# Four graph layers on one Trainium2 core: attention probabilities scaled on GpSimd instead of outputs scaled on VectorE

## The chip, the cores and the metric

The kernel runs on one core of one Trainium2 chip. The metric is the device time of one execution in microseconds; for the kernel before it is 1346.93 us, the median of three runs (1345.33 to 1346.96).

## The reference

A batch of 32 graphs of 256 nodes with 256 features each goes through four layers. Each ends in a sum with its own input and a layer normalisation. All layers share one adjacency matrix of 256 x 256, which is also the attention mask.

```python
def attention(h, adj, Wq, bq, Wk, bk, Wv, bv, Wo, bo):        # layers 1 and 3
    q, k, v = split_heads(h @ Wq.T + bq), ...                  # 8 heads of 32
    scores = einsum('bhqd,bhkd->bhqk', q, k) / sqrt(32)
    scores = where(adj == 0, -inf, scores)
    attn = softmax(scores, axis=-1)
    out = einsum('bhqk,bhkd->bhqd', attn, v)
    return merge_heads(out) @ Wo.T + bo
x = layernorm(x + message_passing(x))      # layer 0: degrees, adj @ (x W)
x = layernorm(x + attention(x))            # layer 1
x = layernorm(x + graph_attention(x))      # layer 2: one head, scores from two vectors
x = layernorm(x + attention(x))            # layer 3
```

The change is in layers 1 and 3.

## The kernel before, in words

The activations of all 32 graphs stay in SBUF (`x_res`). Five engine programs run side by side, each an in-order queue, and meet at semaphores: TensorE (PE), ScalarE (ACT), VectorE (DVE), GpSimd (POOL) and SyncE, which issues the loads and stores. In each layer every engine runs one `step(g)` per graph: six steps written out, a hardware loop that holds two steps in one turn, and the last steps written out again. One such step is called a round here. There is no planner: what an engine does in a round, and in which order, is the order of the calls in its `step`. A round mixes three graphs: g itself (`now`), the next (`after`), whose projections are made, and the one before (`before`), whose output is finished. The layer behind starts its first steps while the last graphs of an attention layer still drain (`OPENED_AFTER`).

In an attention round, a graph takes this way.

- TensorE transposes x (line 402; ScalarE makes the high part, line 410, VectorE the low part, line 415). The projections q, k and v and the output projection multiply in three passes, high x high, high x low, low x high (`three_pass`, line 238), twelve matmuls each.
- TensorE makes the scores of four heads at once, in four tiles of 32 rows (`scores`, line 733). VectorE adds the mask and takes the row minimum of the negated, scaled scores, one instruction per half head, and writes the masked scores to SBUF (`masked_max`, line 959). ScalarE applies the exponential in place, with the row sums as accumulator output (`exps`, line 879).
- TensorE transposes a head's probabilities by four 128x128 matmuls with the identity into one PSUM bank, `BANK_PT` (`transpose_probs`, line 753). All heads share this bank, so head h + 1 can be transposed only when head h has been copied out: even heads by VectorE (`pt_even`, line 969), odd heads by ScalarE (`pt_odd`, line 889).
- TensorE multiplies four heads' transposed probabilities with v, in tiles of 32 columns (`pv`, line 770). The result is the transposed output of four heads, not yet divided by the row sums.
- The division: VectorE takes the reciprocal of the sixteen sums (`recip_sums`, line 974), GpSimd spreads them over the columns of each head, times a factor that is zero in rows without any neighbour (`recip_rows`, line 663), TensorE transposes that (`transpose_recip`, line 789), ScalarE copies it (line 895), and VectorE multiplies the outputs with it (`normalize_o`, line 980). ScalarE then makes the high part (`o_high`, line 901) and GpSimd the low part (`o_low`, line 671) for the output projection.
- VectorE adds the residual (`y_sum`, line 1005; GpSimd had added the bias to x, line 494) and takes mean and variance (lines 433, 441), GpSimd makes the inverse deviation (lines 448, 452) and normalises (line 460), and SyncE stores.

The order of TensorE's round before is: transposes of head 0, second weighted sum of the graph before, head 1, reciprocals, second scores, head 2, k, head 3, v, head 4, first weighted sum, head 5, x, first scores of the next graph, head 6, output projection, head 7, q. These lines hold the rule of the shared bank:

```python
def transpose_probs(g, h):
    pe.wait_ge(S["exp_ready"], g.count(H, h + 1))
    ...
    elif h % 2:
        pe.wait_ge(S["pt_even"], g.count(H // 2, (h + 1) // 2))
    ...
    else:
        wait(pe, S["pt_odd"], g.count(H // 2, h // 2))
```

The last graph of a layer used a second bank for its heads 3, 5 and 7.

## Time and profile before

The profiled execution took 1347.01 us; its span from the first instruction to the last is 1344.7 us.

| Engine | busy us | share of the span | instructions |
|---|---|---|---|
| PE | 1288.6 | 96% | 11768 |
| PE weight loads | 1085.5 | 81% | 11768 |
| DVE | 1041.5 | 77% | 3847 |
| ACT | 1053.6 | 78% | 3187 |
| POOL | 580.3 | 43% | 906 |

| Chain that ended last, by engine | PE | DVE | issue | ACT | DMA | DVEq | POOL |
|---|---|---|---|---|---|---|---|
| share of the span | 84% | 7% | 4% | 2% | 1% | 1% | 1% |

"Busy" is the time in which at least one instruction of the engine ran; matmuls overlap and their ends are modelled, so a busy PE may still be waiting a little. The chain is followed back from the last instruction, at each step to what released it. "Issue" is time in which an engine waited for nothing that the profile shows. The two attention layers lie at about 186 to 678 us and 852 to 1345 us; the rest are the preparation and layers 0 and 2.

### The profile page before, as it was taken

Reading aid. Unit: us, or ns where it says so; the run is one execution under the profiler, and the core shown is the slowest. Engines: PE = TensorE matmul, PEld = TensorE weight load, DVE = VectorE, ACT = ScalarE, POOL = GpSimd, SP = SyncE. Lnnn points to the kernel's source line nnn. Section 1 sums busy time; section 2 is a strip of 40 time slices with the busy share of each in tenths; the row PEclk is TensorE's granted clock in tenths of the full one; section 3 lists DMA queues with packets and bytes.
Section 4 is the critical chain, followed back from the end, with each engine's and each line's share of the span. In section 5 each row is a group of like instructions: output and inputs, shape, how many; then the busy total and the mean of one; then the engine's idle time right before and its main releaser. Section 6 shows DMA issues by size and latency. Waiting matters only on the chain.

```text
span 1344.7 us, 39558 instructions
## 1 busy us (share of the span) xinstructions
PE 1288.6 (96%) x11768; PEld 1085.5 (81%) x11768; DVE 1041.5 (77%) x3847; ACT 1053.6 (78%) x3187; POOL 580.3 (43%) x906
## 2 busy tenths in 40 slices
PE   5999989999999999999899998899999999999996
PEld 4888877888888888888589887688888888888884
DVE  5788857787878787878689998578787778777875
ACT  3444458888888888888767877588888888888885
POOL 3555523454445444544413333234444444444453
PEclk8999989999999999999999999899999999999998
DMA  4233210101010101010022222101001100110000
GB/s 145 95 117 117 102 71 25 41 33 39 31 39 31 39 31 39 31 39 25 33 95 109 94 109 87 40 33 41 33 31 39 39 31 33 38 39 31 36 21 32
DMA packets 50744, 71.83 MB, mean 53 GB/s; under 512 B 6000, under 2 KB 26096, under 8 KB 50672
## 3 DMA queue, kind: packets, MB, share of 16 engines
q1 hardware_dynamic: 50672, 70.93, 14.7%
q8 instruction: 37, 0.61, 0.2%
q14 instruction: 35, 0.29, 0.1%
HBM read 12.20 MB, written 8.39 MB: 15 GB/s over the span
## 4 chain that ended last, share of the span: by engine, by line
PE 84%; DVE 7%; issue 4%; ACT 2%; DMA 1%; DVEq 1%; POOL 1%; SPq 0%; POOLq 0%; ACTq 0%
PE ps L238 38%; PE ps L753 19%; PE ps L733 10%; PE ps L770 9%; PE ps L402 3%; PE ps L789 2%; PE ps L1123 2%; DVE probs L1205 1%; DVE stats L433 1%; DVE probs_t L1262 1%; ACT probs L879 1%; DVE probs_t L1216 1%; DMA x_res<-in_L_gnn_Wo 0%; PE ps L288 0%; DVE mean_var L441 0%
## 5 line engine op out<-in xcount | busy, mean ns | idle before, releaser
L879 ACT ACTIVATE probs<-probs,neg_max 128x256 f32<-128x256 f32 x1024 | 509.5, 502 | 34.4 <-DVE neg_max L959 34.2
L959 DVE CUSTOM_DVE_ANT_0 probs<-ps,mask 128x256 f32<-128x256 f32 x1024 | 367.9, 416 | 12.4 <-PE ps L733 10.5
L753 PE MATMUL ps<-ident,probs 128*128 128x128 f32 x2048 | 322.8, 280 | 11.9 <-ACT probs L879 6.1
L753 PEld LDWEIGHTS ps<-ident,probs 128*128 128x128 f32 x2048 | 225.4, 141 | 109.8 <-issue 60.5
L663 POOL TENSOR_SCALAR recip_rep<-recip,defined 128x256 f32<-128x256 f32 x128 | 59.6, 476 | 374.1 <-DVE recip L974 374.1
L889 ACT ACTIVATE probs_t<-ps 128x512 f32<-128x512 f32 x256 | 153.0, 598 | 79.7 <-PE ps L753 79.7
L879 ACT ACTIVATION_READ_ACCUMULATOR probs<-probs,neg_max 128x1 f32 x1024 | 197.3, 193 | 0.0
L969 DVE COPY probs_t<-ps 128x512 f32<-128x512 f32 x256 | 175.5, 685 | 7.6 <-PE ps L753 5.4
L415 DVE TENSOR_TENSOR xt_l<-ps,xt_h 128x512 fp32r<-128x512 f32 x96 | 66.0, 688 | 135.0 <-ACT xt_h L410 135.0
L448 POOL TENSOR_SCALAR var_eps<-mean_var 128x2 f32<-128x2 f32 x128 | 24.5, 191 | 312.9 <-DVE mean_var L441 312.9
L460 POOL TENSOR_SCALAR y_out<-y_sb,mean_var,rstd 128x256 f32<-128x256 f32 x124 | 150.8, 1221 | 16.2 <-POOL rstd L452 16.2
L733 PE MATMUL ps<-k_sb,q_sb 32*128 32x256 f32 x2048 | 149.8, 407 | 4.2 <-DVE probs_t L1262 2.2
L770 PE MATMUL ps<-probs_t,v_sb 128*32 128x256 f32 x2048 | 137.0, 385 | 0.0
L733 PEld LDWEIGHTS ps<-k_sb,q_sb 32*128 32x128 f32 x2048 | 94.0, 187 | 29.0 <-issue 21.2
L452 POOL TENSOR_TENSOR rstd<-var_eps,minus_half 128x2 f32<-128x2 f32 x128 | 90.8, 710 | 10.8 <-POOL var_eps L448 0.3
L980 DVE TENSOR_TENSOR o_t<-ps,recip_t 128x512 f32<-128x512 f32 x64 | 44.2, 691 | 62.6 <-ACT recip_t L895 46.6
L494 POOL TENSOR_TENSOR x_res<-x_in,bias_o 128x256 f32 (+1 forms) x128 | 91.7, 737 | 0.0
L770 PEld LDWEIGHTS ps<-probs_t,v_sb 128*32 128x32 f32 x2048 | 53.4, 109 | 43.4 <-issue 21.3
L959 DVE DVE_READ_ACCUMULATOR2_ANT neg_max<- 128x1 f32 x1024 | 85.0, 83 | 0.0
L671 POOL TENSOR_TENSOR o_t_l<-o_t,o_t_h 128x512 fp32r<-128x512 f32 x62 | 80.4, 1297 | 8.5 <-ACT o_t_h L901 8.5
L402 PE MATMUL ps<-ident,x_in 128*128 128x128 f32 x512 | 78.5, 277 | 5.2 <-POOLq L277 1.9
L410 ACT ACTIVATE xt_h<-ps 128x512 fp32r<-128x512 f32 x96 | 57.1, 594 | 25.8 <-PE ps L402 25.1
(183 smaller groups left out, 3387.1 us busy)
## 6 DMA issues: line engine op xcount, KB each, us to landing
x_res<-y_out SPq DMA_DIRECT2D x96, 256.0 KB, 2.3
x_in<-x_res SPq DMA_DIRECT2D x96, 256.0 KB, 2.3
x_in<-in_x SPq DMA_DIRECT2D x32, 256.0 KB, 2.7
out_y<-y_out SPq DMA_DIRECT2D x32, 256.0 KB, 2.1
x_res<-in_L_gnn_W SPq DMA_DIRECT2D x3, 256.0 KB, 4.1
x_res<-in_L_gnn_Wq SPq DMA_DIRECT2D x2, 256.0 KB, 5.0
x_res<-in_L_gnn_Wk SPq DMA_DIRECT2D x2, 256.0 KB, 5.2
x_res<-in_L_gnn_Wv SPq DMA_DIRECT2D x2, 256.0 KB, 5.5
```

Source lines behind the costliest of these rows:

```text
L238: last = nc.tensor.matmul(pe_out, st[a], mv[b], start=(i == 0), stop=(i == n - 1))
L402: last = nc.tensor.transpose(ps[:, BANK_X, dt * N + nt * P:dt * N + (nt + 1) * P], x_in[:, g.par, nt * D + dt * P:nt * D + (dt + 1) * P], ...
L452: nc.gpsimd.tensor_tensor(rstd[:], var_eps[:], minus_half[:], ALU.pow).then_inc(self.s["rstd_ready"], 1)
L460: last = nc.gpsimd.tensor_scalar(y_out[:, g.par, nt * D:(nt + 1) * D], self.y(g)[:, nt, :], mean_var[:, nt, 0:1], rstd[:, nt:nt + 1], ALU. ...
L494: last = nc.gpsimd.tensor_tensor(self.x_of(g, slice(nt, nt + 1)), x_in[:, g.par, s], const[nt], ALU.add)
L733: last = nc.tensor.matmul(ps[:, BANK_S + a, qt * N:(qt + 1) * N], q_sb[head, g.par, ot, qt * P:(qt + 1) * P], k_sb[head, g.par, ot, :], st ...
L753: last = nc.tensor.transpose(ps[:, bank, kt * N + qt * P:kt * N + (qt + 1) * P], probs[:, h, qt, kt * P:(kt + 1) * P], ident[:])
L770: last = nc.tensor.matmul(ps[a * DH:(a + 1) * DH, BANK_O, ot * N:(ot + 1) * N], v_sb[:, g.par, kt, h * DH:(h + 1) * DH], probs_t[:, h, kt ...
L879: last = nc.scalar.activation(probs[:, h, qt, :], probs[:, h, qt, :], ACT.Exp, bias=neg_max[:, g.par, j:j + 1], scale=-1.0, accum_out=sums ...
L889: nc.scalar.activation(probs_t[:, h, :], ps[:, self.probs_bank(g, h), :], ACT.Copy).then_inc(S["pt_odd"], 1)
L959: last = nc.vector.tensor_tensor_reduce(probs[:, h, qt, :], ps[:, BANK_S + h % HG, qt * N:(qt + 1) * N], mask[:, qt, :], -SCALE, HIGHEST, ...
L969: nc.vector.tensor_copy(probs_t[:, h, :], ps[:, BANK_PT, :]).then_inc(S["pt_even"], 1)
```

## The change

Each head's probabilities are now divided by their row sums before they are transposed. VectorE takes the reciprocals in five small instructions per graph, each behind the exponentials it needs; GpSimd multiplies the probabilities in place, two instructions per head; TensorE's transposes wait for that (`scaled`) and no longer for the exponentials. The transposed reciprocals, their copy and the multiplication of the outputs are gone. The high and low parts are made straight from PSUM, the low part now by VectorE. The factor for rows without neighbours has moved into `y_sum`, which becomes two fused instructions. Heads 6 and 7 of a graph are transposed in the next round, and the calls in the rounds of all engines stand in another order. The second bank for the last graph is gone. In the diff below, unchanged helper code, the removed functions' bodies and waits that are only renamed are cut.

```diff
-        recip = sb("recip", [P, 2 * H])
-        recip_rep = sb("recip_rep", [P, NT, D])
-        recip_t = sb("recip_t", [P, DT, N])
+        recip = sb("recip", [P, 2, 2 * H])
...
 # gpsimd
-                def recip_rows(g):
...
-                def o_low(g):
...
+                def scale(g, h):
+                    pool.wait_ge(S["recip_ready"], g.count(5, (h + 1) // 2 + 1))
+                    part(pool)
+                    for qt in range(NT):
+                        j = NT * h + qt
+                        last = nc.gpsimd.tensor_scalar(probs[:, h, qt, :], probs[:, h, qt, :],
+                                                       recip[:, g.par, j:j + 1], 1.0, ALU.mult, ALU.mult)
+                    last.then_inc(S["scaled"], 1)
+                def normalize_tile(g, nt):
...
                 def step(g):
-                    if g.has(-1):
-                        recip_rows(g + -1)
-                    if g.has(1):
-                        self.pool_residual(pool, g + 1, [bias_o[self.L][:]] * NT)
+                    now, after, older = g.has(0), g.has(1), g.has(-2) and not g.is_number(B + 1)
+                    if g.is_number(0):
+                        scale(g, 0)
                     if g.has(-2):
                         self.pool_rstd(pool, g + -2)
-                    if g.has(-2) and not g.is_number(B + 1):
-                        self.pool_normalize(pool, g + -2)
-                    if g.has(-1) and not g.is_number(B):
-                        o_low(g + -1)
+                    if after:
+                        self.pool_residual(pool, g + 1, [bias_o[self.L][:]] * NT)
+                    if now:
+                        scale(g, 1)
+                        scale(g, 2)
+                    if older:
+                        normalize_tile(g + -2, 0)
+                    if now:
+                        scale(g, 3)
+                        scale(g, 4)
+                    if older:
+                        normalize_tile(g + -2, 1)
+                    if now:
+                        scale(g, 5)
+                        scale(g, 6)
+                        scale(g, 7)
+                    if after and not g.is_number(-1):
+                        scale(g + 1, 0)
 # tensor
                 def transpose_probs(g, h):
-                    pe.wait_ge(S["exp_ready"], g.count(H, h + 1))
...
+                    pe.wait_ge(S["scaled"], g.count(H, h + 1))
+                    if h % 2:
                         pe.wait_ge(S["pt_even"], g.count(H // 2, (h + 1) // 2))
...
-                def transpose_recip(g):
...
```

TensorE's round after the change, in order (g - 1 is the graph before, g + 1 the next): q(g + 1), head 6 (g - 1), k(g + 1), head 7 (g - 1), second scores (g), head 0 (g), second weighted sum (g - 1), head 1, v(g + 1), head 2, first half of the output projection (g - 1), x (g + 2), head 3, first scores (g + 1), head 4, second half of the output projection (g - 1), first weighted sum (g), head 5.

```diff
 # scalar
                 def o_high(g):
-                    act.wait_ge(S["o_ready"], g.count(1, 1))
+                    act.wait_ge(S["pv_done"], g.count(2, 2))
                     wait(act, S["y_ps"], g.count())
-                    nc.scalar.activation(o_parts[HIGH][:], o_t[:], ACT.Copy).then_inc(S["o_high"], 1)
+                    nc.scalar.activation(o_parts[HIGH][:].rearrange("p t n -> p (t n)"), ps[:, BANK_O, :], ACT.Copy
+                                         ).then_inc(S["o_high"], 1)
```

ScalarE's round after, in order: `pt_odd` 5 (g - 1), q copy (g + 1), exponential 2, `pt_odd` 7 (g - 1), exponentials 3 and 4, `o_high` (g - 1), `pt_odd` 1, exponential 5, v copy (g + 1), exponential 6, x high (g + 2), `pt_odd` 3, exponential 7, exponentials 0 and 1 (g + 1).

```diff
 # vector
+                def recip_sums(g, h, n):
+                    dve.wait_ge(S["exp_ready"], g.count(H, h + n))
+                    j = slice(NT * h, NT * (h + n))
+                    nc.vector.reciprocal(recip[:, g.par, j], sums[:, g.par, j]).then_inc(S["recip_ready"], 1)
+                def o_low(g):
                     dve.wait_ge(S["o_high"], g.count(1, 1))
+                    nc.vector.tensor_tensor(o_parts[LOW][:].rearrange("p t n -> p (t n)"), ps[:, BANK_O, :],
                                             o_parts[HIGH][:].bitcast(F32).rearrange("p t n -> p (t n)"),
                                             ALU.subtract).then_inc(S["o_low"], 1)
...
                     wait(dve, S["out_ready"], g.count())
-                    nc.vector.tensor_tensor(y_sb[:].rearrange("p t d -> p (t d)"), ps[:, BANK_PROJ, :],
-                                            self.x_of(g), ALU.add).then_inc(S["y_summed"], 1)
+                    for nt in range(NT):
+                        last = nc.vector.scalar_tensor_tensor(
+                            out=y_sb[:, nt, :], in0=ps[:, BANK_PROJ, nt * D:(nt + 1) * D],
+                            scalar=defined[:, nt:nt + 1], in1=self.x_of(g, slice(nt, nt + 1)),
+                            op0=ALU.mult, op1=ALU.add)
+                    last.then_inc(S["y_summed"], 1)
```

VectorE's round after, in order: `y_sum` and statistics (g - 2), maximum 2, `pt_even` 6 (g - 1), maximum 3, k copy (g + 1), reciprocal of heads 1 and 2, maximum 4, `pt_even` 0, maximum 5, reciprocal of heads 3 and 4, `o_low` (g - 1), maximum 6, `pt_even` 2, maximum 7, reciprocal of heads 5 and 6, x low (g + 2), maximum 0 (g + 1), `pt_even` 4, reciprocal of head 7, maximum 1 (g + 1), reciprocal of head 0 (g + 1).

## Rows read from the trace of the kernel before

**Rows 1.** Windows: length, PE, PEld, DVE, ACT, POOL busy, clock, DMA share, GB/s

```profile
400.00:500.00 100.00, 100.00 (x1025) 82.24 (x1027) 78.16 (x303) 88.57 (x283) 46.73 (x60) 1.00 0.10 37
```

**Rows 2.** Source view of the reciprocal L974, between 250 and 650 us

```profile
L974 DVE RECIPROCAL recip<-sums x26: 241/243/245, 263.5 to 636.3; 128x16 f32<-128x16 f32 x26
```

**Rows 3.** The chain of waits, 400 to 430 us (start, us, what)

```profile
402.13 0.43 PE ps L789 x4
```

**Rows 4.** Timeline of weight loads, one round (start, us, engine, line, idle before)

```profile
401.48 0.42 PEld L753 LDWEIGHTS ps<-ident,probs 128*128 128x128 f32 x4 [0.41 <-DVE probs_t L969]
401.86 0.47 PEld L789 LDWEIGHTS ps<-ident,recip_rep 128*128 128x128 f32 x4
402.50 0.74 PEld L733 LDWEIGHTS ps<-k_sb,q_sb 32*128 32x128 f32 x16 [0.17 <-issue]
403.57 0.42 PEld L753 LDWEIGHTS ps<-ident,probs 128*128 128x128 f32 x4 [0.33 <-issue]
405.41 0.46 PEld L753 LDWEIGHTS ps<-ident,probs 128*128 128x128 f32 x4
407.91 0.59 PEld L770 LDWEIGHTS ps<-probs_t,v_sb 128*32 128x32 f32 x16 [0.17 <-issue]
408.91 0.42 PEld L753 LDWEIGHTS ps<-ident,probs 128*128 128x128 f32 x4 [0.41 <-DVE probs_t L969]
```

**Rows 5.** Timeline, transpose behind a weighted sum, no copy waited for

```profile
874.21 0.42 PEld L753 LDWEIGHTS ps<-ident,probs 128*128 128x128 f32 x4 [0.41 <-issue]
```

**Rows 6.** Timeline, VectorE waiting for a scores stage

```profile
1314.38 1.15 PE L733 MATMUL ps<-k_sb,q_sb 32*128 32x256 f32 x16
1315.78 0.43 DVE L959 CUSTOM_DVE_ANT_0 probs<-ps,mask 128x256 f32<-128x256 f32 x1 [2.12 <-PE ps L733]
```

**Rows 7.** Timeline, maximum, copy, exponential, reciprocal of one head

```profile
456.11 0.42 DVE L959 CUSTOM_DVE_ANT_0 probs<-ps,mask 128x256 f32<-128x256 f32 x1
456.80 0.69 DVE L969 COPY probs_t<-ps 128x512 f32<-128x512 f32 x1
457.00 0.51 ACT L879 ACTIVATE probs<-probs,neg_max 128x256 f32<-128x256 f32 x1 [0.56 <-DVE neg_max L959]
457.40 0.24 DVE L974 RECIPROCAL recip<-sums 128x16 f32<-128x16 f32 x1
```

**Rows 8.** Timeline, ScalarE in the round of rows 4

```profile
406.64 0.50 ACT L879 ACTIVATE probs<-probs,neg_max 128x256 f32<-128x256 f32 x1
407.63 0.58 ACT L867 ACTIVATE v_sb<-ps 128x512 f32<-128x512 f32 x1
409.60 0.60 ACT L889 ACTIVATE probs_t<-ps 128x512 f32<-128x512 f32 x1 [0.42 <-PE ps L753]
410.10 0.59 ACT L410 ACTIVATE xt_h<-ps 128x512 fp32r<-128x512 f32 x1
```

**Rows 9.** Timeline, VectorE's copy ahead of the transpose at 401.48

```profile
400.67 0.69 DVE L969 COPY probs_t<-ps 128x512 f32<-128x512 f32 x1
```

**Rows 10.** GpSimd's groups by form (count, busy, mean ns, idle before)

```profile
L460 POOL TENSOR_SCALAR y_out<-y_sb,mean_var,rstd 128x256 f32<-128x256 f32 x124 | 150.8, 1221 | 16.2 <-POOL rstd L452 16.2
L452 POOL TENSOR_TENSOR rstd<-var_eps,minus_half 128x2 f32<-128x2 f32 x128 | 90.8, 710 | 10.8 <-POOL var_eps L448 0.3
L494 POOL TENSOR_TENSOR x_res<-x_in,bias_o 128x256 f32 x88 | 63.0, 737 | 0.0
L663 POOL TENSOR_SCALAR recip_rep<-recip,defined 128x256 f32<-128x256 f32 x128 | 59.6, 476 | 374.1 <-DVE recip L974 374.1
L448 POOL TENSOR_SCALAR var_eps<-mean_var 128x2 f32<-128x2 f32 x128 | 24.5, 191 | 312.9 <-DVE mean_var L441 312.9
```

**Rows 11.** Timeline, GpSimd beside a VectorE instruction with two SBUF inputs

```profile
669.53 0.69 DVE L986 TENSOR_TENSOR o_t_l<-o_t,o_t_h 128x512 fp32r<-128x512 f32 x1 [0.69 <-ACT o_t_h L901]
669.66 2.87 POOL L460 TENSOR_SCALAR y_out<-y_sb,mean_var,rstd 128x256 f32<-128x256 f32 x2 [0.24 <-POOL rstd L452]
```

**Rows 12.** VectorE's group of the fused sum in the third layer

```profile
L1262 DVE SCALAR_TENSOR_TENSOR probs_t<-ps,src_recip,x_res 128x256 f32<-128x256 f32 x64 | 28.0, 479 | 4.8 <-issue 2.7 <-PE ps L1123 1.0
```

More of the change, by code:

```diff
@@ L774, in pv @@
                     last.then_inc(S["pv_done"], 1)
-                def transpose_recip(g):
-                    pe.wait_ge(S["recip_rep_ready"], g.count(1, 1))
-                    if g.is_number(B - 1):
-                        pe.wait_ge(S["pt_odd"], g.count(H // 2, H // 2))
-                        if self.L == 1:
-                            pe.wait_ge(layers[2].s["xt_low"], 1)
-                    if g.has(2):
-                        pe.wait_ge(S["q_ready"], g.count(1, 3))
-                    if g.has(1):
-                        pe.wait_ge(S["v_ready"], g.count(1, 2))
-                    for ot in range(DT):
-                        for qt in range(NT):
-                            last = nc.tensor.transpose(
-                                ps[:, BANK_X, ot * N + qt * P:ot * N + (qt + 1) * P],
-                                recip_rep[:, qt, ot * P:(ot + 1) * P], ident[:])
-                    last.then_inc(S["recip_t_ps"], 1)
                 def project_out(g, nt):
@@ L813, in step @@
                         q(g + 1)
+                    if before:
+                        transpose_probs(g + -1, 6)
+                    if after:
+                        k(g + 1, 0)
+                        k(g + 1, 1)
+                    if before:
+                        transpose_probs(g + -1, 7)
                     if now:
+                        scores(g, 1)
                         transpose_probs(g, 0)
@@ L819, in step @@
                         transpose_probs(g, 1)
-                    if before:
-                        transpose_recip(g + -1)
-                    if now:
-                        scores(g, 1)
-                        transpose_probs(g, 2)
-                    if after:
-                        k(g + 1, 0)
-                        k(g + 1, 1)
-                    if now:
-                        transpose_probs(g, 3)
                     if after:
@@ L832, in step @@
                     if now:
-                        transpose_probs(g, 4)
-                        pv(g, 0)
-                        transpose_probs(g, 5)
+                        transpose_probs(g, 2)
+                    if before:
+                        project_out(g + -1, 0)
                     if g.has(2):
@@ L839, in step @@
                         self.pe_transpose_x(pe, g + 2)
+                    if now:
+                        transpose_probs(g, 3)
                     if after and not g.is_number(-1):
@@ L842, in step @@
                     if now:
-                        transpose_probs(g, 6)
-                    if g.is_number(B - 1):
-                        transpose_probs(g, 7)
+                        transpose_probs(g, 4)
                     if before:
-                        project_out(g + -1, 0)
                         project_out(g + -1, 1)
-                    if now and not g.is_number(B - 1):
-                        transpose_probs(g, 7)
+                    if now:
+                        pv(g, 0)
+                        transpose_probs(g, 5)
                 return step
@@ L875, in exps @@
                     if h == 0:
-                        wait(act, S["recip_ready"], g.count(1, -1))
+                        wait(act, S["recip_ready"], g.count(5, -5))
                     for qt in range(NT):
@@ L933, in step @@
                     if now:
+                        pt_odd(g, 3)
                         exps(g, 7)
-                    if g.is_number(B - 1):
-                        pt_odd(g, 7)
+                    if after and not g.is_number(-1):
+                        exps(g + 1, 0)
+                        exps(g + 1, 1)
                 return step
@@ L1036, in step @@
                     if now:
-                        pt_even(g, 4)
+                        recip_sums(g, 1, 2)
+                        masked_max(g, 4)
+                        pt_even(g, 0)
+                        masked_max(g, 5)
+                        recip_sums(g, 3, 2)
+                    if before:
+                        o_low(g + -1)
+                    if now:
+                        masked_max(g, 6)
+                        pt_even(g, 2)
+                        masked_max(g, 7)
+                        recip_sums(g, 5, 2)
                     if g.has(2):
```

109 lines of the change are left out of this document (28 added, 81 removed).

## The prediction

> **What bounds the kernel now.** Read the windows first. In a stretch of 100 us inside an attention layer TensorE has no idle slice and its granted clock is 1.00, ScalarE is busy 88.57 us, VectorE 78.16, GpSimd 46.73 [rows 1]. The source view of the reciprocal, one instruction per round, gives the round: 25 steps between 263.5 and 636.3 us, so 14.91 us [rows 2]. The chain of waits then shows whose time that is: through a round it names TensorE's stages and nothing else, and the transposes of the reciprocals are 0.43 us of it [rows 3]. As a busy TensorE can hide short waits, the timeline of weight loads is the last view: it gives the stages start to start [rows 4]. A head's four transposes take 0.38 (401.48 to 401.86) behind a stage of 32-row or 32-column tiles; the four ahead of such a stage take 0.64 (to 402.50), 0.2 of it the change of tiling; a scores stage takes 1.07 (to 403.57); transposes plus a projection of twelve 1.84 (to 405.41), so a projection is 1.45; transposes between full-array stages are then 0.43. A weighted sum takes 1.00 (407.91 to 408.91), with 0.41 idle at its end that is put down to VectorE's copy; but the same 0.41 stands behind one where no copy was awaited [rows 5], so the stage costs 1.00 anyway.
>
> **The change part by part.** TensorE loses four transposes in each of 64 rounds. The old order adds up to 14.88 by these stages. The new one: q 1.45, head 6 0.43, k 1.45, head 7 0.64, scores 1.07, head 0 0.58 (0.38 and the 0.2), weighted sum 1.00, head 1 0.38, v 1.45, head 2 0.43, half the output projection 0.72, x 0.43, head 3 0.64, scores 1.07, head 4 0.38, the other half 0.72 and 0.2, weighted sum 1.00, head 5 0.38: 14.42. TensorE alone would gain 0.46 us a round.
>
> The single bank for transposed probabilities must be emptied between any two heads, and in the new order three places have too little work, or too much ahead of the copy.
>
> First, scores to head 1. TensorE needs 1.07 + 0.58 + 1.00 = 2.65 from the second scores to head 1. But VectorE now takes the maximum of head 4 *before* it copies head 0. It can start 1.40 after the scores start [rows 6]; a head's maximum takes 0.69 (456.11 to 456.80) [rows 7]; copy and hand-over to TensorE 0.81 (400.67 to 401.48) [rows 9, 4]: 2.90. TensorE waits 0.25; with a hand-over 0.05 shorter 0.20. I take 0.23. Queued behind it: VectorE's maximum of head 5, and for that ScalarE's exponential.
>
> Second, scores of the next graph to head 6. TensorE: 1.07 + 0.38 + 0.92 + 1.00 + 0.38 + 1.45 = 5.20. Beside it runs 1.40, maximum 0 0.69, copy of head 4 0.60 (456.80 to 457.40), a reciprocal, maximum 1 until its exponential starts 0.89 (456.11 to 457.00) [rows 7], the exponential 0.99 (406.64 to 407.63), the copy of head 5 0.60 [rows 8], a hand-over of 0.12. That is 5.29 and the reciprocal, which now has 2 columns; the 16-column one holds the queue up to 0.24 [rows 7], and 0 is the other end. 5.29 to 5.53, less 0.05 for faster hand-overs: a wait of 0.04 to 0.33; I take 0.12, near the low end, since two columns are few.
>
> Third, x and head 3. ScalarE does the exponential of head 4 (which waits for that late maximum, 2.29 after the scores), then the high part of the output 0.50, the copy of head 1 0.50 (409.60 to 410.10), exponential 5, then v, 0.58 and 0.12: 2.29 + 0.99 + 0.50 + 0.50 + 0.99 + 0.70 = 5.97, which is 3.07 after head 1 at 2.90. TensorE gets to x after 0.38 + 1.45 + 0.43 + 0.72 = 2.98. A wait of 0 to 0.09; I take 0.04. At the other places the copier is early: head 7 to scores and head 0 is 1.71 on TensorE against some 0.7 + 0.60 + 0.12 for ScalarE's copy (it starts 0.69 after the load, 408.91 to 409.60) [rows 4, 8].
>
> So 0.39 of waits (0.24 to 0.67) against 0.46 saved: 0.07 us a round, with ends of +0.22 and -0.21.
>
> The other engines' sums. ScalarE loses one copy of 0.6 from 13.2 us a round (88.57% of 14.91). VectorE has 11.65; it gains two fused sums of 0.479 [rows 12] for one of 0.69 (the old sum was as wide as the copy) and four more reciprocals of at most 0.24: 12.9 at most. The split of the low part comes to it and the old normalisation goes, both one 512-wide pass. GpSimd loses the reciprocal rows and the split, and gains sixteen scalings of 128x256. The trace has no such row, but L663 is the same operation with the same kinds of scalars and as many elements: 0.476; the nearest others are the two-tensor sum, 0.737, and the normalisation, which subtracts, 1.221 [rows 10]. I take 0.476: 7.6 + 2 x 0.737 + 2 x 1.221 + 0.19 + 0.71 = 12.4 of about 14.8. Its cover ends at (14.84 - 4.82) / 16 = 0.626 each. Every scaling is issued two or more heads ahead of its transpose, so the extra step costs nothing while that holds: the tightest is head 1, whose reciprocal stands behind the copy of k: the k stage ends 0.64 + 2.90 us before head 1, and that copy (a 512-wide pass, some 0.7), the reciprocal, hand-overs and two scalings (0.95) take some 2.2.
>
> One row speaks against leaning on GpSimd: beside a VectorE subtraction with both inputs in SBUF, its pair of normalisations took 2.87 us, 1.43 each against a mean of 1.221 [rows 11, 10]. At that ratio a scaling is 0.56, still under 0.626.
> The Trainium skill (SBUF — State Buffer, Who interferes with whom) has GpSimd share a read path with VectorE's second SBUF input and wait out such an instruction; the trace agrees in that one place. By that rule the new round has no such partner, as the subtraction now reads PSUM and SBUF, and the scaling stays at the price of the row; this lowers the chance of the GpSimd rival below.
>
> The waits on load, store and residual keep their order on SyncE's queue; the residual is issued behind one small step on GpSimd and has most of a round until it is used. At the ends of the two layers the scaling adds about 0.24 + 2 x 0.476 to the last head, and the reciprocal's transposes, copy and normalisation, about 0.6 each, go: an estimate from these rows, even, with 3 us either way for all four edges.
>
> The sum: 0.07 x 62 steps between rounds (31 in each attention layer) is 4.3 us. The profiled execution took 1347.01 us, 0.08 above the median of the three: 1347.0 - 4.3 = 1342.7, forecast 1343.
>
> **The rivals.** *Full saving.* If the waits are already hidden, for instance because the copies are faster than I join them, all 0.46 shows: 28.5 us, 1318 to 1319. For it: the old order has places as tight as the new (1.5 us between heads) and loses little there. Against: the maximum ahead of head 0's copy is in program order, and nothing removes it.
>
> *VectorE's queue decides.* It has 12.9 at most, but cannot fill all its waits: for both scores stages, for the high parts of x and of the output, and for five reciprocals each behind its exponential. If those come to 2.3 us instead of the 1.9 that would just fit 14.8, the round is 15.2, 0.3 above now: +18 us, 1365; at 2.1 it is 15.0 and 1353. It decides once its work and unfilled waits pass 14.91. For it: every reciprocal is an in-order wait with a maximum or copy behind it. Against: 78% busy now, so 3.3 us a round are free today.
>
> *GpSimd becomes the bound*, above 0.626 a scaling. At 0.737 the round is 16.6: +1.7 x 62 = +105 us, 1452; at 1.221, 24.4 and some +590 us.
>
> **How the numbers follow.** Small change as summed, with its own range 1333 to 1352: 0.52 (faster 0.28, same 0.17, slower 0.07). Full saving or most of it: 0.20, faster. VectorE's queue: 0.22 (same 0.06, slower 0.16). GpSimd: 0.06, slower. A measurement of this kernel can tell about 0.2% (2.7 us) from no change: faster 0.48, same 0.23, slower 0.29. The range leaves out the GpSimd case and half of the full saving: 1325 to 1360.
>
> **What would show it.** The reciprocal's source view gives the new round: 14.84 if the sum holds, 14.45 for the full saving, above 14.91 for the queue. The weight load of head 1 should show a wait of about 0.2 on VectorE's copy; head 6 one on ScalarE's; x one on v. GpSimd's scaling should read about 476 ns and its line never release a transpose in the chain of waits. It is wrong if the chain holds much VectorE or GpSimd, or if the attention rounds keep 14.45.

## The result and the profile after

The changed kernel takes **1365.84 us** (1364.71 to 1370.10, four runs) against 1346.95 (1345.33 to 1347.42, four runs) before: 1.0144 times, 95% interval 1.0132 to 1.0156. The forecast was 1343, range 1325 to 1360: it is slower, and outside the range.

The windows view of the stretch of [rows 1] (length, PE, PEld, DVE, ACT, POOL busy, clock, DMA share, GB/s):

```profile
400.00:500.00 100.00, 96.72 (x969) 78.32 (x968) 83.91 (x338) 82.82 (x268) 79.18 (x145) 1.00 0.09 34
```

TensorE, which had no idle slice, now stands still for 3.28 of 100 us; no other engine is near full. The page's chain of waits, by engine, had PE 84%, DVE 7% before and has now:

```profile
PE 61%; DVE 22%; issue 11%; DVEq 2%; POOL 1%; ACT 1%; DMA 1%; SPq 0%; POOLq 0%; ACTq 0%
```

The source views (count, duration min/median/max in ns, first and last start) of the low part of the output, one per round, between 250 and 640 us, and of the copies of q, two per round, one line for each attention layer:

```profile
L950 DVE TENSOR_TENSOR o_t_l<-ps,o_t_h x26: 691/692/693, 255.2 to 633.8; 128x512 fp32r<-128x512 f32 x26
...
L837 ACT ACTIVATE q_sb<-ps,bias_q x64: 454/468/477, 179.6 to 642.9; 128x256 f32<-128x256 f32 x64
L837 ACT ACTIVATE q_sb<-ps,bias_q x64: 455/468/475, 859.0 to 1322.2; 128x256 f32<-128x256 f32 x64
```

and the copies of q before the change:

```profile
L860 ACT ACTIVATE q_sb<-ps,bias_q x64: 454/467/476, 179.2 to 639.0; 128x256 f32<-128x256 f32 x64
L860 ACT ACTIVATE q_sb<-ps,bias_q x64: 453/467/474, 845.3 to 1305.4; 128x256 f32<-128x256 f32 x64
```

The round is 378.6 / 25 = 15.14 on average, against 14.91 [rows 2]. The copies of q split the 20.2 us between the two profiled spans (1344.7 and 1364.9): 0.4 before the first copy, 3.5 and 3.1 within the two layers, **9.8 between them** (206.3 to 216.1, with the first attention layer's end in it) and **3.4 behind the last copy**. Within a layer the average hides two kinds of round. The timeline of the low part (start, us, engine, line, idle before):

```profile
391.50 0.69 DVE L950 TENSOR_TENSOR o_t_l<-ps,o_t_h 128x512 fp32r<-128x512 f32 x1 [0.26 <-ACT o_t_h L872]
407.06 0.69 DVE L950 TENSOR_TENSOR o_t_l<-ps,o_t_h 128x512 fp32r<-128x512 f32 x1 [0.27 <-ACT o_t_h L872]
421.89 0.69 DVE L950 TENSOR_TENSOR o_t_l<-ps,o_t_h 128x512 fp32r<-128x512 f32 x1 [0.26 <-ACT o_t_h L872]
437.44 0.69 DVE L950 TENSOR_TENSOR o_t_l<-ps,o_t_h 128x512 fp32r<-128x512 f32 x1 [0.27 <-ACT o_t_h L872]
```

The rounds are 15.56, 14.83 and 15.55 us: every second one is 0.7 longer (by the copies of q 15.63 and 14.77; before the change 14.98 and 14.86). The hardware loop has two graphs in its body, and the long round is the one that follows its turn. VectorE's timeline, first without a turn, then over one:

```profile
413.67 0.16 DVE L946 RECIPROCAL recip<-sums 128x2 f32<-128x2 f32 x1
413.87 0.88 DVE L969 SCALAR_TENSOR_TENSOR y_sb<-ps,defined,x_res 128x256 f32<-128x256 f32 x2
414.78 0.75 DVE L431 BATCH_NORM_STATS2 stats<-y_sb 128x6 f32<-128x256 f32 x2
415.72 0.25 DVE L439 BATCH_NORM_AGGREGATE mean_var<-stats 128x2 f32<-128x6 f32 x2 [0.18 <-DVE stats L431]
...
416.65 0.69 DVE L940 COPY probs_t<-ps 128x512 f32<-128x512 f32 x1
...
417.94 0.87 DVE L917 TENSOR_SCALAR k_sb<-ps,bias_k 128x256 f32<-128x256 f32 x2
...
428.51 0.16 DVE L946 RECIPROCAL recip<-sums 128x2 f32<-128x2 f32 x1
429.20 0.88 DVE L969 SCALAR_TENSOR_TENSOR y_sb<-ps,defined,x_res 128x256 f32<-128x256 f32 x2 [0.53 <-issue]
...
431.45 0.42 DVE L930 CUSTOM_DVE_ANT_0 probs<-ps,mask 128x256 f32<-128x256 f32 x1 [0.16 <-issue]
...
432.14 0.69 DVE L940 COPY probs_t<-ps 128x512 f32<-128x512 f32 x1
```

and the weight loads of head 7, first without a turn, and then of head 7, the second scores and head 1 over one:

```profile
417.39 0.42 PEld L750 LDWEIGHTS ps<-ident,probs 128*128 128x128 f32 x4
...
432.88 0.42 PEld L750 LDWEIGHTS ps<-ident,probs 128*128 128x128 f32 x4 [0.74 <-DVE probs_t L940]
433.56 0.74 PEld L737 LDWEIGHTS ps<-k_sb,q_sb 32*128 32x128 f32 x16 [0.26 <-DVE neg_max L930]
...
436.46 0.14 PEld L750 LDWEIGHTS ps<-ident,probs 128*128 128x128 f32 x1 [0.64 <-DVE probs_t L940]
```

VectorE's step ends with the reciprocal of the next graph's head 0, and then the loop turns. Without a turn the sum follows at once; over one there is 0.53 of "issue" and 0.16 more ahead of the next maximum. Nearly all of it arrives at the copy of head 6, which starts 2.98 behind that reciprocal without a turn and 3.63 over one, and head 7's transposes wait 0.74 for that copy. Even without a turn there is nothing to spare: the copy of 416.65 ends at 417.34, and head 7 loads at 417.39.

### The profile page after: what moved, and what is told of

The parts are those of the page before. It is cut to its first block, busy times and chain, and to the rows that moved or that the text cites. A ratio compares the mean times of both kernels' runs of the same rounds, so it can differ in the third digit from the quotient of the medians.

```text
span 1364.9 us, 40515 instructions
## 1 busy us (share of the span) xinstructions
PE 1282.4 (94%) x11512; PEld 1066.1 (78%) x11512; DVE 1101.3 (81%) x4165; ACT 1021.0 (75%) x3123; POOL 905.3 (66%) x1740
## 4 chain that ended last, share of the span: by engine, by line
PE 61%; DVE 22%; issue 11%; DVEq 2%; POOL 1%; ACT 1%; DMA 1%; SPq 0%; POOLq 0%; ACTq 0%
PE ps L236 29%; PE ps L750 14%; PE ps L737 10%; DVE probs_t L940 4%; DVE probs L930 4%; PE ps L400 4%; DVE stats L431 3%; PE ps L767 2%; DVE y_sb L969 2%; PE ps L1093 2%; DVE neg_max L930 2%; POOL probs L653 1%; DVE probs L1175 1%; DVE probs_t L1232 1%; DVE probs_t L1186 1%
## 5 line engine op out<-in xcount | busy, mean ns | idle before, releaser
L653 POOL TENSOR_SCALAR probs<-probs,recip 128x256 f32<-128x256 f32 x1024 | 471.6, 479 | 132.7 <-DVE recip L946 128.8
L930 DVE CUSTOM_DVE_ANT_0 probs<-ps,mask 128x256 f32<-128x256 f32 x1024 | 389.8, 419 | 77.2 <-PE ps L737 70.6
L750 PEld LDWEIGHTS ps<-ident,probs 128*128 128x128 f32 x2048 | 222.5, 141 | 144.8 <-issue 72.4
L408 ACT ACTIVATE xt_h<-ps 128x512 fp32r<-128x512 f32 x96 | 57.0, 594 | 29.6 <-PE ps L400 29.0
L837 ACT ACTIVATE q_sb<-ps,bias_q 128x256 f32<-128x256 f32 x128 | 53.6, 470 | 32.2 <-PE ps L236 32.1
L477 ACT ACTIVATE y_out<-probs_t,shift,rstd 128x256 f32<-128x256 f32 x128 | 69.2, 589 | 8.3 <-POOL shift L469 8.3
```

The lines of the kernel that those rows point to most:

```text
L653: last = nc.gpsimd.tensor_scalar(probs[:, h, qt, :], probs[:, h, qt, :], recip[:, g.par, j:j + 1], 1.0, ALU.mult, ALU.mult)
L750: last = nc.tensor.transpose(ps[:, BANK_PT, kt * N + qt * P:kt * N + (qt + 1) * P], probs[:, h, qt, kt * P:(kt + 1) * P], ident[:])
L930: last = nc.vector.tensor_tensor_reduce(probs[:, h, qt, :], ps[:, BANK_S + h % HG, qt * N:(qt + 1) * N], mask[:, qt, :], -SCALE, HIGHEST, ...
```

## The experiments

Medians of the kernel before lay between 1346.5 and 1347.4 beside these runs. A round's length below is the distance between two starts of the low part.

**Is it the turn? Four graphs per turn (e2).**

```diff
-        with eng.Fori(0, (B - HEAD - 4) // 2) as t:
+        with eng.Fori(0, (B - HEAD - 4) // 4) as t:   # HEAD 8; four steps in the body
```

> The changed kernel with four graphs in each turn of the hardware loop in place of two (and eight graphs ahead of it in place of six), so 5 turns per layer in place of 11. Turn theory: the step over a turn is 0.86 us longer than one within the loop's body, 0.73 of it new; 6 turns fewer in each of two attention layers give -9 to -10 us, about 1356, and the long round stands at every fourth place. Rival, the alternation belongs to the parity of the graph (which half of the buffers it uses): every second round stays at 15.6 us, and the time at 1365.

1375.27 us, ratio 1.0208 (1.0191 to 1.0225): slower still. Rounds read 14.90, 15.09, 14.74 and **20.19**, the last over the turn. Alternation by parity is out, as a body of four has one long round and not two. But the theory's price of a turn was wrong for this body: VectorE's timeline has, at the turn,

```profile
366.19 0.16 DVE L946 RECIPROCAL recip<-sums 128x2 f32<-128x2 f32 x1
369.46 0.88 DVE L969 SCALAR_TENSOR_TENSOR y_sb<-ps,defined,x_res 128x256 f32<-128x256 f32 x2 [3.11 <-issue]
```

A longer body made its own turn dearer, 3.11 against 0.53. Not all of the 20.19 is that wait: behind the turns of the first attention layer TensorE's granted clock falls to its lower level (last section). In the second attention layer it stayed at 1.00 behind two of the four turns, and there the round over the turn is 18.05.

**Less work ahead of the late copy: statistics later (e3).**

```diff
                         y_sum(g + -2)
-                        self.dve_stats(dve, g + -2)
 ...
                         masked_max(g, 3)
+                        self.dve_stats(dve, g + -2)   # if g.has(-2)
```

> The changed kernel with the statistics of the finished graph moved on VectorE from ahead of the maximum of head 2 to behind the maximum of head 3. Turn theory: at a turn the late work is the sum (0.88 us), the statistics (about 0.9), the maximum of head 2 and the copy of head 6, in this order, and head 7's transposes wait 0.74 for that copy; with the statistics behind it the copy comes about 0.9 us earlier, head 7 waits no more, and rounds with a turn fall to about 14.9: -15 us, 1350; the ends of the layers gain a further 1 to 2 us. Rival, VectorE has too much work in every round: the same work is only moved, the copy of k or the maximum of head 4 is late in its place, and the time stays within 3 us of 1365.

1438.63 us, ratio 1.0665 (1.0645 to 1.0685). The timelines of the weight loads and of GpSimd name the place:

```profile
424.89 0.53 PEld L750 LDWEIGHTS ps<-ident,probs 128*128 128x128 f32 x4 [2.27 <-issue]
```

```profile
421.35 0.19 POOL L446 TENSOR_SCALAR var_eps<-mean_var 128x2 f32<-128x2 f32 x1 [3.73 <-DVE mean_var L439]
421.63 0.72 POOL L450 TENSOR_TENSOR rstd<-var_eps,minus_half 128x2 f32<-128x2 f32 x1
422.32 1.42 POOL L492 TENSOR_TENSOR x_res<-x_in,bias_o 128x256 f32 x2
423.83 1.85 POOL L653 TENSOR_SCALAR probs<-probs,recip 128x256 f32<-128x256 f32 x4
```

GpSimd waits in order for the statistics, and head 1's scaling stands behind standard deviation and residual: head 1 (at 424.89) comes 1.9 late. That is neither the theory nor the rival: a wait that had cost nothing on GpSimd became the bound. Part of the loss is the clock. The profiled execution took 1453.39 us, and its rounds take 16.2 to 16.4 us where the granted clock stays at 1.00, 17.7 to 17.8 where it falls (0.72 between 424 and 430 us).

**The reciprocal of head 0 later (e1), and its scaling later too (e8).**

```diff
                         masked_max(g + 1, 1)
-                        recip_sums(g + 1, 0, 1)
 ...
                         masked_max(g, 2)
+                        recip_sums(g, 0, 1)
```

> The changed kernel, with the reciprocal of the next graph's head 0 moved from the end of VectorE's step (where the hardware loop turns right behind it) to behind the maximum of head 2 in the next step. Turn theory: the reciprocal waits in order for an exponential, so VectorE's sequencer comes to the loop's branch late and the branch stands bare (0.53 us of issue ahead of the sum); with a maximum of 0.69 us as the last instruction the branch is covered, the copy of head 6 comes some 0.4 us earlier at a turn, and a round with a turn falls from 15.6 to about 15.2: 22 turns give -8 to -10 us, 1356 to 1358. Rival, VectorE has too much work in every round: only the order of the same work changes, 1365 and rounds as before. Rival, GpSimd decides: the scaling of head 0 comes later, so not faster, 1365 or more.

1378.93 us, ratio 1.0233 (1.0216 to 1.0250), rounds of 15.18 and 15.48. The turn is covered: the sum follows the maximum of head 1 with no idle time, and the load of head 7 no longer shows the wait of 0.74. But head 1 now waits in every round:

```profile
437.83 0.42 PEld L750 LDWEIGHTS ps<-ident,probs 128*128 128x128 f32 x4
...
441.94 0.42 PEld L750 LDWEIGHTS ps<-ident,probs 128*128 128x128 f32 x4 [1.18 <-DVE probs_t L940]
```

The row puts it down to VectorE; GpSimd's timeline has head 1's scalings (the first two of four) from 440.88 to 441.8, right ahead of the load, behind the same two operations as in e3:

```profile
437.39 0.93 POOL L653 TENSOR_SCALAR probs<-probs,recip 128x256 f32<-128x256 f32 x2 [2.76 <-DVE recip L946]
...
439.37 1.42 POOL L492 TENSOR_TENSOR x_res<-x_in,bias_o 128x256 f32 x2
440.88 1.84 POOL L653 TENSOR_SCALAR probs<-probs,recip 128x256 f32<-128x256 f32 x4
```

e8 decides between the two readings: the same edit, and on GpSimd

```diff
-                    if g.is_number(0):
+                    if after:
+                        self.pool_residual(pool, g + 1, [bias_o[self.L][:]] * NT)
+                    if now:
                         scale(g, 0)
                     if g.has(-2):
                         self.pool_rstd(pool, g + -2)
-                    if after:
-                        self.pool_residual(pool, g + 1, [bias_o[self.L][:]] * NT)
...
-                    if after and not g.is_number(-1):
-                        scale(g + 1, 0)
```

> The changed kernel with head 0's reciprocal behind the maximum of head 2 of the next step, as in the first experiment, and now with head 0's scaling on GpSimd behind the residual sum and ahead of the standard deviation. Theory: in the first experiment the turn was covered (head 7 waited 0.10 in place of 0.74), but GpSimd held the standard deviation and the residual sum (2.6 us) behind the late scaling of head 0, so head 1's scaling was late and head 1 waited 1.15 in place of 0.64 in every round. With the residual ahead that goes: rounds 14.75 and 14.9, 1350 to 1353. Rival, head 1 waited for VectorE's copy of head 0: the rounds stay at 15.2 and 15.45, 1378.

**1347.27 us**, ratio 1.0002 (0.9993 to 1.0012), rounds of 14.91 and 14.70: 18.6 us back, nearly all that the change had lost. Head 1's idle time falls from 1.18 to 0.64 over a turn, so it had waited for GpSimd. The sum stands flush behind the maximum at a turn:

```profile
454.12 0.42 DVE L928 CUSTOM_DVE_ANT_0 probs<-ps,mask 128x256 f32<-128x256 f32 x1
...
454.47 0.87 DVE L967 SCALAR_TENSOR_TENSOR y_sb<-ps,defined,x_res 128x256 f32<-128x256 f32 x2
```

**GpSimd's order alone (e14):** `pool_residual` ahead of `pool_rstd`, nothing else.

> The changed kernel with GpSimd's residual sum ahead of the standard deviation, nothing else. Theory: the loss at the turn is VectorE's, which the reciprocal's place decides; rounds stay at 14.75 and 15.6, 1363 to 1367. Rival, the order on GpSimd gave the gain: rounds fall as in the run of 1347, 1347 to 1352.

1365.89 us, ratio 1.0146 (1.0129 to 1.0163); rounds of 15.54 and 14.84. So this part of GpSimd's order gains nothing by itself: the gain of e8 needs the reciprocal off the end of VectorE's step, and GpSimd's order lets it through.

**Copy of head 6 ahead of the maximum of head 2 (e6).**

```diff
-                        masked_max(g, 2)
                         pt_even(g + -1, 6)
+                        masked_max(g, 2)
                         masked_max(g, 3)
```

> The changed kernel with two lines of VectorE's order exchanged: the copy of head 6 ahead of the maximum of head 2, not behind it. Theory of the full stretch: from the maximum of the next graph's head 0 to the copy of head 6 VectorE works without a gap, with no slack left against TensorE's head 7, so that the loop turn's extra (about 0.7 us of branch and register work) passes straight into the round. The exchange takes 0.69 out of the stretch: the wait of 0.74 ahead of head 7 goes, rounds with a turn fall from 15.63 to about 14.8, the others stay at 14.7: -15 to -18 us, 1348 to 1351. Rival, the turn's cost sits in TensorE's or ScalarE's own branch: rounds with a turn stay above 15.4. Rival, the late maximum of head 2 delays head 7's or head 1's copy through ScalarE: the round stays above 15 in all places.

1376.78 us, ratio 1.0213 (1.0191 to 1.0235), rounds of 15.40 and 15.07. Head 7 no longer waits, but the second scores do, 0.52 in rounds without a turn (0.26 in the changed kernel) and at a turn

```profile
466.55 0.74 PEld L737 LDWEIGHTS ps<-k_sb,q_sb 32*128 32x128 f32 x16 [0.85 <-DVE neg_max L930]
```

The stretch without slack is longer than the theory had it: it ends not at head 6's copy but at the maximum of head 3, for which the second scores wait. Exchanging two parts of it gains nothing; and the copy cannot start before head 6 is transposed, for which VectorE idles 0.23 in rounds without a turn.

**The ends of the layers (e5; e7 with e6; e10 with e8).** Heads 6 and 7 of the last graph go back into its own step, with heads 3, 5 and 7 in the second bank:

```diff
+                    if g.is_number(B - 1):
+                        transpose_probs(g, 6)
+                        transpose_probs(g, 7)   # probs_bank: BANK_X for heads 3, 5, 7
```

> The changed kernel with the end of each attention layer as before the change: the last graph's heads 6 and 7 are transposed at the end of that graph's own step, heads 3, 5 and 7 into the second bank. Theory of the ends: the segments from the last graph's q to the next layer and to the end grew by 10.1 and 3.4 us, since one bank is handed back and forth at 1.4 to 1.5 us a head, and heads 6 and 7 come behind the sum and statistics of the graph before; this gives back 6 to 12 us, 1353 to 1359, with the rounds unchanged. Rival, the ends grew because of the scaling chain itself (exponential, reciprocal, scaling in series for the last head): under 2 us back.

1360.82 us, ratio 1.0094 (1.0076 to 1.0113): 5.0 back, rounds unchanged. The timeline of the last graph's heads 5, 6, 7 and its second weighted sum, in the changed kernel:

```profile
670.22 0.42 PEld L750 LDWEIGHTS ps<-ident,probs 128*128 128x128 f32 x4 [0.41 <-issue]
672.55 0.42 PEld L750 LDWEIGHTS ps<-ident,probs 128*128 128x128 f32 x4 [1.48 <-issue]
675.36 0.42 PEld L750 LDWEIGHTS ps<-ident,probs 128*128 128x128 f32 x4 [2.39 <-issue]
676.77 0.23 PEld L767 LDWEIGHTS ps<-probs_t,v_sb 128*32 128x32 f32 x8 [0.99 <-issue]
```

and in e5:

```profile
668.52 0.85 PEld L763 LDWEIGHTS ps<-ident,probs 128*128 128x128 f32 x8 [0.41 <-issue]
669.92 0.42 PEld L763 LDWEIGHTS ps<-ident,probs 128*128 128x128 f32 x4 [0.55 <-POOL probs L659]
671.87 0.59 PEld L780 LDWEIGHTS ps<-probs_t,v_sb 128*32 128x32 f32 x16 [0.17 <-issue]
```

The weighted sum comes 4.9 us earlier. Two things changed together, and no run parts them: the heads need not hand one bank back and forth, and nothing of the graph before stands ahead.

> The exchange of head 6's copy and head 2's maximum together with the old end of the layers (heads 6 and 7 of the last graph in its own step, second bank). If both losses are separate, their gains add: -15 to -18 and -5 us, 1343 to 1346, equal to the kernel before within 0.3%. If the longer ends were part of the same VectorE stretch, the second adds under 2 us: 1347 to 1350.

1367.72 us, ratio 1.0146 (1.0126 to 1.0167): 9.1 less than e6, more than the 5.0 of e5, as by the copies of q the ends in e6 were themselves 5.0 longer than in the changed kernel. The longer rounds of e6 remain.

> Head 0's reciprocal and scaling later, as in the run that came to 1347, together with the old end of the layers. If turn and ends are two separate losses, their gains add: 1347.3 less 5.0 is 1342, some 0.4% below the kernel before. If the later reciprocal has already shortened the ends, the second edit adds under 2 us: 1346.

**1342.94 us**, ratio 0.9970 (0.9958 to 0.9981), seven runs: the two gains add (18.6 and 5.0 expected 1342.2), and this order beats the kernel before.

**Is GpSimd's throughput a limit? Half the scaling (e11).** `for qt in range(1)` in place of `range(NT)` in the scaling, which leaves out one of the two row halves of each head.

> The changed kernel, with GpSimd scaling only the first of the two row halves of each head (half of the scaling is left out): 3.6 us less on GpSimd in every round. Theory of VectorE's full stretch and the loop turn: GpSimd's throughput doesn't bound, rounds stay at 14.7 and 15.6, and 1362 to 1366. Rival, GpSimd is the new limit: rounds fall below 14.6 and the time below 1350.

1367.44 us, ratio 1.0139 (1.0120 to 1.0159); the rounds stay as they were. Its throughput is no limit.

**What are the removed transposes worth (e13)?** The kernel before, with `range(1)` in both loops of `transpose_recip`, which leaves out three of the four transposes.

> The kernel before the change with one transpose of the reciprocals in place of four (the other three quarters of the reciprocals are left out), everything else and every wait as it is: TensorE loses three transposes of about 0.1 us in each of 64 rounds, nothing is moved. If the old order was bound by TensorE alone, as the prediction took it, the round falls from 14.91 to about 14.6: -18 to -20 us, 1327 to 1329. Rival, other engines (VectorE's or ScalarE's chain) stand right behind TensorE in the old order as well: under 8 us.

1345.65 us, ratio 0.9988 (0.9979 to 0.9997): 1.7 us of the 18 to 20. By the starts of the weight loads 0.3 us a round goes at the reciprocal's stage, and nearly all of it returns behind scores, head 2 and k, at head 3:

```profile
448.65 0.42 PEld L753 LDWEIGHTS ps<-ident,probs 128*128 128x128 f32 x4 [0.26 <-DVE probs_t L969]
```

So in the old order as well VectorE's copies stood right behind TensorE, although TensorE showed no idle slice.

**Taking head 1's wait away (e9, e12).** Both have the old ends; e9 on the changed kernel, e12 on e8. Core of e9's order (e12 gives heads 3 and 4 a reciprocal each, keeps head 6 behind the maximum of head 2, and copies head 5 earlier):

```diff
-                        masked_max(g, 4)
                         pt_even(g, 0)
+                        masked_max(g, 4)
 ... ScalarE:
-                        exps(g, 4)
                         o_high(g + -1)
                         pt_odd(g, 1)
+                        exps(g, 4)
```

> The changed kernel with the old end of the layers and new orders on two engines. VectorE: copy of head 6 ahead of the maximum of head 2, copy of head 0 ahead of the maximum of head 4, copy of head 2 ahead of that of head 6, reciprocals later. ScalarE: high part of the output and copy of head 1 ahead of head 4's exponential, v ahead of head 5's. Theory: the wait of 0.2 to 0.25 of head 1 for the copy of head 0 was the rest of the 0.46 us that the removed transposes are worth; without it the rounds come to 14.45 to 14.55, 1328 to 1335. Rival, VectorE has too much work for 14.5 us of round wherever it stands (12.4 busy and waits that it can't fill): rounds of 14.7 or more, 1345 or more.

1403.95 us, ratio 1.0418 (1.0396 to 1.0440). Head 1's wait is gone, but 0.53 of idle time stands ahead of the second scores, put down to a maximum, and 0.3 to 0.5 ahead of each of heads 3 and 6 and the first scores.

> The later reciprocal and scaling and the old ends, and beside them a second try to take the wait off head 1: copy of head 0 ahead of the maximum of head 4, a reciprocal of its own for heads 3 and 4, high part of the output, copy of head 1, v and x ahead of the exponentials of heads 4, 5 and 6, copy of head 5 ahead of the exponential of the next graph's head 1. Theory: head 1's wait of about 0.2 was the whole rest between 14.64 and the 14.42 of TensorE's stages; without it rounds come to 14.45 to 14.55, 1330 to 1336. Rival, the exponentials that come later make head 3, the first scores or the second scores wait in its place, as they did in the first try: 1342 or more.

1347.86 us, ratio 0.9997 (0.9986 to 1.0007): the rival again. It is 4.9 above e10: head 1's wait is gone, head 5 has 0.56 to 0.64 of idle time in its place, of which 0.41 is usual, and both scores show up to 0.25 where 0.17 is usual. That a round of 14.42 can be reached is not shown.

**Does shortening the stretch cure the rest (e15)?** On e10:

```diff
 # vector; dve_stats(g - 2), ahead of masked_max(g, 2), now ends without the aggregation
                         recip_sums(g, 1, 2)
+                        if g.has(-2):
+                            self.dve_aggr(dve, g + -2)
...
 # gpsimd
-                    if g.has(-2):
-                        self.pool_rstd(pool, g + -2)
                     if now:
                         scale(g, 1)
                         scale(g, 2)
-                    if older:
-                        normalize_tile(g + -2, 0)
+                    if g.has(-2):
+                        self.pool_rstd(pool, g + -2)
                     if now:
                         scale(g, 3)
                         scale(g, 4)
                     if older:
+                        normalize_tile(g + -2, 0)
                         normalize_tile(g + -2, 1)
```

> The best version so far (1342.9: later reciprocal and scaling, old ends), with the aggregation of the statistics (two instructions and their wait, some 0.35 us) moved on VectorE from ahead of the maximum of head 2 to behind the reciprocals of heads 1 and 2, where VectorE is idle for 0.5 us, and the standard deviation on GpSimd behind the scaling of head 2. Theory of the full stretch: the rounds over a turn lose most of their 0.35 us, 14.98 to about 14.7; 22 of them give -5 to -7 us, 1336 to 1338. Rival, the rest at the turn is TensorE's own branch or a register chain elsewhere: 14.98 stays, 1343. Rival, the later standard deviation makes GpSimd late for head 3 or 5: rounds above 15, 1350 or more.

**1336.25 us** (1335.38 to 1339.48), ratio **0.9930** (0.9912 to 0.9948): 0.7% faster than the kernel before, and 29.6 us faster than the change as it was made. The edit moves work on two engines, so GpSimd's order is a second possible cause. The weight loads speak for VectorE's: head 1, where GpSimd's lateness had shown, has 0.58 and 0.63 of idle time against 0.57 and 0.64 in e10, while over a turn the 0.10 ahead of head 7 goes and that ahead of the second scores falls from 0.26 to 0.17. Rounds are even:

```profile
402.50 0.69 DVE L971 TENSOR_TENSOR o_t_l<-ps,o_t_h 128x512 fp32r<-128x512 f32 x1 [0.27 <-ACT o_t_h L890]
417.20 0.69 DVE L971 TENSOR_TENSOR o_t_l<-ps,o_t_h 128x512 fp32r<-128x512 f32 x1 [0.26 <-ACT o_t_h L890]
431.90 0.69 DVE L971 TENSOR_TENSOR o_t_l<-ps,o_t_h 128x512 fp32r<-128x512 f32 x1 [0.27 <-ACT o_t_h L890]
```

## Why the prediction was wrong

- **The stages and the three waits.** In rounds without a turn the total held, 14.77 to 14.83 against 14.84, in part by luck. Head 1 has 0.58 of idle time there and 0.64 over a turn, of which 0.41 stands behind any weighted sum [rows 5]: it waits 0.17 to 0.23, forecast 0.23. Head 6 and x, given 0.12 and 0.04, wait nothing in these rounds. With 14.42 for the stages and 0.17 for head 1, the 14.77 leaves 0.18 that the sum did not have, in small pieces; 0.09 of it stands ahead of the second scores (0.26 where 0.17 is usual).
- **The failing step: a fourth place, where the copier was said to be "early".** What the prediction checked there was ScalarE's copy of head 7 for head 0. VectorE's chain to head 7's own transposes and to the second scores (maximum of the next head 0, copy of 4, maximum of 1, sum, statistics, maximum of 2, copy of 6, maximum of 3) was never added up. From its first maximum at 411.62 to the last at 417.94, without a turn, it has no pause but 0.18, and the copy of 6 ends 0.05 before head 7. The sums of whole rounds (12.9 at most of 14.8) could not show that. e6 shows where the stretch ends; e15 that taking some 0.35 out of it is worth 6.7 us against e10.
- **The missing term: the loop's turn.** It has no price in the prediction. The mean of [rows 2] hid 14.86 and 14.98. In the new order the turn follows an in-order wait and meets a stretch without slack: 0.65 more (15.63 against 14.98) in 11 long rounds a layer, some 14 us. e1 and e8 show the turn covered once a maximum stands last.
- **The ends: "even, with 3 us either way".** They cost 9.8 + 3.4 = 13.2 us; in each layer the round after the first, 2.4 shorter by the copies of q and not foreseen either, hides some of this. By the copies of q, e10 has 209.5 between the layers and 39.6 at the end, against 206.3 and 39.3 before: 9.7 of the 13.2 are given back; 3.5 stay, and their cause is open. The turn's 14 and the ends' 13.2, less some 7 in the other rounds, make the 20.2 between the spans.
- **GpSimd.** The scaling was priced at 476 ns and takes 479:

```profile
L653 POOL TENSOR_SCALAR probs<-probs,recip 128x256 f32<-128x256 f32 x1024 | 471.6, 479 | 132.7 <-DVE recip L946 128.8
```

  Its throughput is free (e11). Its order is not: e1 and e3 lose 13 and 73 us against the changed kernel through what stands ahead of one scaling, in e3 with the clock's fall on top. "Never releasing a transpose" was too strong: the chain has 1% of POOL.
- **The rivals.** "VectorE's queue decides" named round and time (15.0 to 15.2, 1353 to 1365), and each in-order reciprocal as the cause; it had 0.22. The round, 15.14, came out inside it and the time at its upper end; VectorE is the engine, and one of those reciprocals, head 0's, is part of the cause. But its condition, work and unfilled waits summed over a whole round, was not: e15 has the same work on VectorE in rounds of 14.70, with another order and the old ends. "Full saving" fell with e13, in which the old order gave back 1.7 us over 62 rounds, 0.03 of some 0.3 a round. So the opening step, that TensorE's stages alone bound the kernel before, was too strong as well: it rested on a busy TensorE, behind which VectorE's copies came with almost no slack.

## What to carry to other kernels

Add up each engine's in-order work between two points at which another engine must wait for it, not only per round; an engine at 84% can be full in the stretch that counts. Look at rounds one by one across a loop's turn, and end an engine's loop body with long work, not with a wait. When an operation is moved, check what stands behind it in its consumer's queue: here GpSimd's order turned two right ideas into losses.

## What the runs showed of the hardware

- With a waiting reciprocal last, VectorE's idle time at a turn is 0.53 us; with a maximum last it is none. The source views of the loop's line (L86) show the turn itself, first in the changed kernel, then in e2 with four graphs in the body:

```profile
L86 DVEq COMPARE_BRANCH  x1: 56/56/56, 428.6 to 428.6; - x1
L86 DVEq FUSED_REGOPS  x1: 74/74/74, 428.9 to 428.9; - x1
...
L86 DVEq COMPARE_BRANCH  x1: 63/63/63, 366.2 to 366.2; - x1
L86 DVEq FUSED_REGOPS  x1: 85/85/85, 369.1 to 369.1; - x1
```

  In the changed kernel the branch starts right behind the start of the reciprocal, which waited until 428.51; the next register instruction comes 0.3 us behind it, and a wait and one more register instruction stand ahead of the sum at 429.20. In e8 the branch starts at 453.4, before the last maximum does (454.12), so that all this is hidden. The Trainium skill (Advanced Engine Details and Errata, Control Flow Timing) gives about 108 ns for a compare-and-branch; the trace's record of it is 56 ns on VectorE, but the engine stood idle for five times the 108, as register instructions and a wait come before the next sum.
- With four graphs in the body VectorE's idle time at the turn is 3.11 us, and 2.9 of it lie between the branch and the next instruction; TensorE, ScalarE and GpSimd keep 0.3 or less there. From one turn to the next the trace records 333 instructions of VectorE, 246 of ScalarE and 173 of GpSimd; with two graphs in the body VectorE has 171. The instruction queues move nothing between 310 and 610 us in the changed kernel, and 21 packets between 365 and 630 us in e2 (141 in place of 76 in the whole run): inside the loop of e2, instructions were fetched again. That VectorE waited for this fetch is inferred from the two, as no run varied the size alone. The Trainium skill (Advanced Engine Details and Errata, ISA Cache) has an instruction cache of two lines of 256 instructions on such engines: 171 are fewer than one line holds, 333 more than one and fewer than both, so it is open whether that size sets the limit here.
- The granted clock fell behind such a turn. The windows view of e2, first from the turn on, then inside the fall and behind it:

```profile
366.50:376.00 9.50, 6.78 (x51) 5.34 (x48) 4.81 (x18) 4.88 (x16) 4.57 (x10) 0.78 0.06 24
372.00:378.00 6.00, 5.08 (x34) 3.06 (x36) 3.97 (x17) 3.26 (x12) 5.14 (x8) 0.50 0.12 44
380.00:420.00 40.00, 39.67 (x397) 32.76 (x395) 34.37 (x137) 34.16 (x112) 31.10 (x59) 1.00 0.09 33
```

  The lower level is 1.2 GHz (0.50), the upper 2.4 GHz (1.00). In the second attention layer of e2 a round over a turn took 18.05 us where the clock stayed at 1.00, and 20.04 where it fell in this way (0.76 between 1179 and 1189 us): an estimated 2.0 us of such a round are the clock's.
